# Three guarded branches in a four-layer transformer, merged into one at the end that reruns the network

**Trace summary.** How to read it: one execution, slowest core, us unless ns; L and a number is a source line. 1 busy time by engine, 2 the same in 40 slices (tenths; PEclk the granted TensorE clock), 3 DMA queues, 4 the chain that set the end, 5 groups by cost and what they waited for, 6 DMA issues and landing times.

```text
span 2381.0 us, 32983 instructions
## 1 busy us (share of the span) xinstructions
PE 1984.1 (83%) x10639; PEld 1149.8 (48%) x10639; DVE 1447.5 (61%) x3345; ACT 1249.5 (52%) x1870; POOL 205.5 (9%) x209
## 2 busy tenths in 40 slices
PE   6999999926799999999659999849928999945794
PEld 2555555526455555555422222238814555524673
DVE  3777777543777776777575443053476666677565
ACT  3555555412465555556349999723325555534442
POOL 0000000023000000000000000035300000002542
PEclk9999999958899999999869999959959999967897
DMA  9100000032000000000000000023110000011311
GB/s 221 1 1 1 1 0 0 1 119 78 7 1 3 2 2 2 2 0 1 4 7 1 1 0 1 2 88 93 45 42 2 1 2 0 1 61 36 89 41 51
DMA packets 75312, 60.13 MB, mean 25 GB/s; under 512 B 21664, under 2 KB 66992, under 8 KB 74800
## 3 DMA queue, kind: packets, MB, share of 16 engines
q1 hardware_dynamic: 69040, 45.74, 7.4%
q0 software_dynamic: 6144, 12.76, 1.6%
HBM read 36.01 MB, written 22.47 MB: 25 GB/s over the span
## 4 chain that ended last, share of the span: by engine, by line
PE 62%; issue 14%; DVE 10%; POOL 6%; ACT 5%; DMA 1%; DVEq 0%; ACTq 0%; SPq 0%; POOLq 0%
PE ot L1109 10%; PE s L681 5%; PE s L1085 5%; PE ot L692 5%; PE s L1087 5%; PE ot L2869 4%; PE s L2894 4%; PE mm L649 4%; PE mm L1122 4%; POOL f_rows L2047 3%; POOL sp_outs L2054 2%; ACT probs L2947 1%; DVE stats L297 1%; PE mm L1068 1%; PE mm L669 1%
## 5 line engine op out<-in xcount | busy, mean ns | idle before, releaser
L1198 ACT ACTIVATE probs<-s,zeros 128x1024 f32<-128x1024 f32 (+4 forms) x384 | 342.2, 922 | 320.2 <-PE s L1087 180.6
L1271 DVE TENSOR_TENSOR big_c<-big_c,probs 128x1024 f32<-128x1024 f32 (+4 forms) x288 | 258.0, 896 | 74.6 <-ACT probs L1198 62.1
L1109 PE MATMUL ot<-probs,big_c 128*64 128x512 f32 (+2 forms) x1280 | 302.9, 575 | 0.0
L2947 ACT ACTIVATE probs<-s,zeros 128x1024 f32<-128x1024 f32 x256 | 267.3, 1113 | 34.7 <-PE s L2894 33.0
L1085 PE MATMUL s<-a1d_q_rows,a1d_k_high 128*128 128x512 f32 (+3 forms) x384 | 159.3, 415 | 7.4 <-DVE a1d_x_lo L931 7.1
L681 PE MATMUL s<-q_ch,k_ch 128*128 128x512 f32 (+3 forms) x384 | 153.7, 500 | 0.0
L786 ACT ACTIVATE probs<-s,zeros,half 128x1024 f32<-128x1024 f32 (+7 forms) x128 | 106.7, 834 | 87.4 <-PE s L681 78.3
L2894 PE MATMUL s<-q_ch,k_ch 64*128 64x512 bf16 x512 | 143.3, 389 | 8.6 <-ACT probs L2947 6.7
L692 PE MATMUL ot<-probs 128*128 128x512 f32 (+3 forms) x384 | 148.5, 496 | 0.1
L1122 PEld LDWEIGHTS mm<-out_w,o_ch 128*128 128x128 f32 x768 | 98.1, 191 | 101.4 <-issue 76.5
L1087 PE MATMUL s<-a1d_q_rows,a1d_k_low 128*128 128x512 f32 (+3 forms) x384 | 142.7, 372 | 0.0
(11 more groups left out here) (363 smaller groups left out, 3685.4 us busy)
## 6 DMA issues: line engine op xcount, KB each, us to landing
f_w_raw<-in_f_w SPq DMA_DIRECT2D x16, 512.0 KB, 6.6
f_rows<-zero_row SPq DMA_DIRECT2D x4, 1518.0 KB, 14.0
f_rows_in<-f_rows SPq DMA_DIRECT2D x12, 396.0 KB, 4.8
f_raw<-in_f_w SPq DMA_DIRECT2D x8, 514.0 KB, 7.7
f_rows_in<-f_rows SPq DMA_DIRECT2D x8, 330.0 KB, 5.4
nrm<-sp_outs SPq DMA_DIRECT2D x4, 512.0 KB, 5.0
nrm_ch<-sp_outs SPq DMA_DIRECT2D x4, 512.0 KB, 4.7
wide_w<-in_a_wqkv SPq DMA_DIRECT2D x1, 1536.0 KB, 7.8
```

The costliest lines, as they stand in the source:

```text
L1109: ins = nc.tensor.matmul(ot[odd * DK:(odd + 1) * DK, a:z], v[:, b, k, h, :], probs[:, k % RING, a:z], start=(j == 0), stop=(k == last_key( ...
L1198: nc.scalar.activation(probs[:, k % RING, low:T], s[x][:, low:T], ACT.Exp, bias=zeros[:], scale=scale).then_inc(exp_done.sem, 1)
L1271: nc.vector.tensor_tensor(part, part, probs[:, k % RING, low_of(k):T], ALU.add).then_inc(summed.sem, 1)
L2947: nc.scalar.activation(probs[:, (k % 2) * G2 + h, :], s[i % 2][:], ACT.Exp, bias=zeros[:], scale=D2 ** -0.5).then_inc(exp_done.sem, 1)
```

**Timings so far.**

| what | before |
|---|---|
| median of 3 runs (lowest, highest) | 2379.36 us (2379.0, 2382.47) |
| the profiled execution's own time | 2383.11 us |
| its span, mean granted TensorE clock | 2381.0 us, 0.914 |
| busy PE, DVE, ACT, POOL | 1984.1, 1447.5, 1249.5, 205.5 us |
| instructions in the span | 32983 |

**Reference program.**

```python
x = _layernorm(x + _L0_attn_ref(x, ...), axis=-1)
x = _layernorm(x + _L0_ffn_ref(x, ...), axis=-1)
x = _layernorm(x + _L1_attn_ref(x, ...), axis=-1)
x = _layernorm(x + _L1_ffn_ref(x, ...), axis=-1)
x = _layernorm(x + _L2_attn_ref(x, ...), axis=-1)
...
x = _layernorm(x + _L3_attn_ref(x, ...), axis=-1)
x = _layernorm(x + _L3_ffn_ref(x, ...), axis=-1)
```

**Change tried.** The branches after a1, a2 and a3 go: in the first pass `otherwise` does nothing. `check` now only counts into a column of its own, and stands behind the next `post_norm`: after f1 for a1, after a2's own, and after a3's. `decide`, in f3 ahead of the last normalisation, sums the three counts and sets one flag. `once_more` adds, at the end of the program, ahead of the store, one branch on every engine, GpSimd too, whose body is the whole network a second time, with the general paths behind the direct ones and the semaphores cleared first; it is skipped when the flag is 0.

```diff
-        count = {"affine": 0, "norm": 0, "turned": 0, "flag": 0}
+        counts_at_first = {"affine": 0, "norm": 0, "turned": 0, "flag": 0, "entries": 0}
+        count = dict(counts_at_first)
+        again = {"pass": 0}
...
         def check(width):
+            n = count["flag"]
             count["flag"] += 1
-            n = count["flag"]
+            count["entries"] += P * width
             sums, good = rec_all[:, 0:width], half[:, 0:width]
             def vector(dve):
                 dve_step.done(dve, nc.vector.tensor_scalar(good, sums, 1.0 / SAFE, None, ALU.is_ge))
                 dve_step.done(dve, nc.vector.scalar_tensor_tensor(good, sums, SAFE, good, ALU.is_le, ALU.mult))
-                nc.vector.tensor_reduce(within[:, 0:1], good, AX.X, ALU.add).then_inc(counted, 1)
-                dve.wait_ge(counted, 2 * n)
-                nc.vector.tensor_scalar(flag[:], mm[0:1, 0:1], float(P * width), None, ALU.is_lt).then_inc(flag_ready, 1)
+                nc.vector.tensor_reduce(within[:, n:n + 1], good, AX.X, ALU.add).then_inc(counted, 1)
+            add(vector=vector)
+        def decide():
+            n, entries = count["flag"], count["entries"]
+            def vector(dve):
+                dve.wait_ge(counted, n + 1)
+                nc.vector.tensor_scalar(flag[:], mm[0:1, 0:1], float(entries), None, ALU.is_lt).then_inc(flag_ready, 1)
             def tensor(pe):
-                pe.wait_ge(counted, 2 * n - 1)
-                nc.tensor.matmul(mm[0:1, 0:1], within[:, 0:1], ones_f[:], start=True, stop=True).then_inc(counted, 1)
+                pe.wait_ge(counted, n)
+                for x in range(n):
+                    ins = nc.tensor.matmul(mm[0:1, 0:1], within[:, x:x + 1], ones_f[:], start=(x == 0), stop=(x == n - 1))
+                ins.then_inc(counted, 1)
             add(vector=vector, tensor=tensor)
@@ -485,46 +508,113 @@
         def otherwise(general):
-            n, at = count["flag"], len(stages)
+            if not again["pass"]:
+                return
+            over, cleared = shared_sem("over"), going_on("general_cleared", 1, 2)
+            def barrier(value, clear):
+                def goes_on(eng):
+                    eng.wait_ge(cleared.sem, cleared.here(0, value))
+                def sync(sp):
+                    sp.sem_inc(over, 1)
+                    goes_on(sp)
+                def tensor(pe):
+                    pe.drain().then_inc(over, 1)
+                    goes_on(pe)
+                    pe.drain()
+                def scalar(act):
+                    act.drain().then_inc(over, 1)
+                    goes_on(act)
+                    act.drain()
+                def vector(dve):
+                    dve.wait_ge(over, 3 * value)
+                    if clear:
+                        for x in shared_sems.values():
+                            dve.sem_clear(x)
+                    dve.drain().then_inc(cleared.sem, 1)
+                add(sync=sync, tensor=tensor, scalar=scalar, vector=vector)
+            barrier(1, False)
             general()
+            barrier(2, True)
+        def once_more(whole):
+            at = len(stages)
+            begin, end = sem("begin_again"), sem("all_at_end")
+            count.update(counts_at_first)
+            dve_step.turn(0, 0, 0)
+            counted_on = [f"sparse_{x}{h}" for x in ("sent", "returned") for h in range(B)]
+            for name, x in rises_so_far.items():
+                if name not in counted_on:
+                    x[1] = 0
+            again["pass"] = 1
+            whole()
             inner = stages[at:]
             del stages[at:]
-            def part(eng, engine, end):
-                eng.wait_ge(flag_ready, n)
+            def part(eng, engine, gate):
+                eng.wait_ge(flag_ready, 1)
                 with eng.If(eng.value_load(flag[:], min_val=0, max_val=1)):
+                    gate()
                     for stage in inner:
                         if engine in stage:
                             stage[engine](eng)
-                    end()
-            over = shared_sem("over")
             def sync(sp):
-                part(sp, "sync", lambda: sp.sem_inc(over, 1))
+                def gate():
+                    sp.wait_ge(end, 3)
+                    sp.sem_inc(end, 1)
+                    sp.wait_ge(begin, 1)
+                    sp.sem_inc(end, 1)
+                part(sp, "sync", gate)
             def tensor(pe):
-                part(pe, "tensor", lambda: pe.drain().then_inc(over, 1))
+                def gate():
+                    pe.drain().then_inc(end, 1)
+                    pe.wait_ge(begin, 1)
+                    pe.drain()
+                part(pe, "tensor", gate)
             def scalar(act):
-                part(act, "scalar", lambda: act.drain().then_inc(over, 1))
+                def gate():
+                    act.wait_ge(end, 1)
+                    act.drain().then_inc(end, 1)
+                    act.wait_ge(begin, 1)
+                    act.drain()
+                part(act, "scalar", gate)
+            def pool(gp):
+                def gate():
+                    gp.wait_ge(end, 2)
+                    gp.drain().then_inc(end, 1)
+                    gp.wait_ge(begin, 1)
+                    gp.drain()
+                part(gp, "pool", gate)
             def vector(dve):
-                before = dve_step.base + dve_step.n
-                def clear():
-                    dve.wait_ge(over, 3)
-                    for x in shared_sems.values():
-                        dve.sem_clear(x)
-                part(dve, "vector", clear)
-                with dve.Else():
-                    dve.sem_inc(dve_step.sem, dve_step.base + dve_step.n - before)
-            add(sync=sync, tensor=tensor, scalar=scalar, vector=vector)
+                def gate():
+                    dve_step.turn(0, 0, 0)
+                    dve.wait_ge(end, 4)
+                    for name, x in sems.items():
+                        if x is not begin and name not in counted_on:
+                            dve.sem_clear(x)
+                    dve.sem_inc(begin, 1)
+                part(dve, "vector", gate)
+            add(sync=sync, tensor=tensor, scalar=scalar, vector=vector, pool=pool)
...
             free = norm_ready, count["norm"] - NT
             attention_64_direct("a1", H1, True, False, x_ch[:], ("nrm_ch", "nrm"), start_res, free)
-            check(H1 * NT)
             otherwise(lambda: attention_64("a1", H1, True, False, x_ch, start_res))
         def attention_3():
@@ -1661,10 +1750,10 @@
             norm_twice(res, nrm, affine[0], affine[1], keep=x_tok)
             turn(nrm, nrm_ch, back=2 * NT)
             attention_64_direct("a3", H3, False, True, nrm_ch[:], ("nrm", "x_ch"), start_res, free)
-            check(H3 * NT)
             otherwise(lambda: attention_64("a3", H3, False, True, nrm_ch, start_res))
             affine_norm(res, res, affine[2], affine[3], plus=x_tok)
             post_norm()
+            check(H3 * NT)
...
             sparse_experts("f3", True, choose, weigh, (norm_ready, count["norm"]), gate_over)
+            if not again["pass"]:
+                decide()
             norm(res, x_tok)
         def ffn_1():
@@ -2665,6 +2756,7 @@
             gain, shift = affine_of("f1", 2)
             norm_twice(res, res, gain, shift)
             post_norm()
+            check(H1 * NT)
         def attention_2():
@@ -3217,20 +3309,29 @@
             prepare()
             without_maxima()
-            check(2 * TURNS * NI)
             otherwise(with_maxima)
+            add(tensor=lambda pe: pe.wait_ge(sems["a2f_o_normed"], 4 * TURNS))
             turn(o_tok, nrm_ch, loaded=True)
             add(tensor=project, vector=add_out)
             post_norm()
+            check(2 * TURNS * NI)
         layer_of = {"a0": attention_0, "a1": attention_1, "a2": attention_2, "a3": attention_3,
                     "f0": ffn_0, "f1": ffn_1, "f2": ffn_2, "f3": ffn_3}
-        start()
-        for name in layers:
-            layer_of[name]()
-
+        def whole():
+
+            for x in (affine_free, tokens_split, route_loaded):
+                x.clear()
+            affine_free.update({0: 0, 4 * D: 0})
+            start()
+            for name in layers:
+                layer_of[name]()
+
+        whole()
+        n_last = count["norm"]
         stored = sem("stored")
-        n_last = count["norm"]
+        once_more(whole)
+        assert count["norm"] == n_last
         def store(sp):
             sp.wait_ge(norm_ready, n_last)
```

More of the change, by code:

```diff
@@ L109, in sb, with alloc_over @@
             return ctx.enter_context(nc.sbuf_tensor(name, shape, dt))
+        views, sems = {}, {}
         def over(name, base, column, shape, dt=F32R):
+            if name not in views:
+                views[name] = alloc_over(name, base, column, shape, dt)
+            return views[name]
+        def alloc_over(name, base, column, shape, dt):
```

(18 more changed lines are left out.)

**Forecast.** TensorE's matmuls fill most of the kernel, but three stops lie on the path of the end. Their 18.1 us, less up to 1.2 for counts and some 0.2 for the decision, gave about 16.5 net: 2363 us, 2355 to 2369.

**Outcome.** Change in run time: -0.77%.

The kernel takes 2361.97 us after the change (median of 4 runs, 2360.72 to 2364.26), against 2380.57 us before (4 runs, 2379.0 to 2382.47): a ratio of 0.9923, 95% interval 0.9905 to 0.994, 18.6 us less. The profiled execution after the change took 2361.22 us.

The account below looks back on a forecast made before the run.

Parts of the forecast that it names:

- The gap is the whole stop and nearly all of it goes: At three mid-program layer ends: gaps of 6.36, 6.34 and 5.40 us, summing to 18.1 us, nearly all expected to go.
- The third gap: After the third layer: 5.40 us, of it 1.2 us count and flag, 4.07 us after the flag without a VectorE instruction.
- The last branch costs nothing, since the output's store covers it: Program end: VectorE's remaining branch, 4.1 us from about 2375.5, ends at 2379.7, covered by the store in a 2381.0 span.
- The moved counts come back with up to 1.2 us, the decision with 0.2: Counts moved behind normalisations hide in VectorE's waits, except ahead of the last network: up to 1.2 us; merged decision some 0.2.
- the clock: Matmul stretches: shifted work meets lower granted clocks, losing some 1% of the span, ending near 2390 us; slower given 0.03.

**Why the prediction came close, and where it missed.**

The kernel took 2361.97 us where 2363 was predicted, with 16.5 us of gain against 18.6 measured. Main cause: three stops on the path of the end are gone. Each held a count, a flag, a register load and a taken branch over a long path that is never used, while nothing else ran. They were 6.36, 6.34 and 5.40 us long and are now 0.03, 0.06 and 0.03; 17.98 us went in the profiled executions, whose spans differ by 21.8 us.

- "The gap is the whole stop and nearly all of it goes": right. The largest part of the second and the third stop was the far jump: with the skipped bodies emptied and the count, the flag and the branch kept, the engines went on 0.9 to 1.0 us behind the flag instead of 4.1 to 4.7, these two gaps fell to 2.64 and 2.24 us, and the kernel took 2372.57 us against 2379.17. With no branch at all, but the flag and its load, it took 2371.85 us. What stays of the gaps then is the count, the flag and the load. (The third gap was split a little wrong: count and flag take 1.34 us up to the flag's end, not 1.2, which is up to its start; the sum doesn't change.) After the first layer the same stop also held back a load of affine rows that the next step needs; it kept that gap at 5.65 us when the jump was short.
- "The last branch costs nothing, since the output's store covers it": this step failed. It was taken as 4.1 us behind the last normalisation, ending ahead of the store. The span ended 6.82 us behind the store's issue instead of 5.45, and with the last branch left out 5.43: 1.4 us are its price. VectorE, from the load of the flag to its first step behind the branch, took 6.5 us, and came there 1.0 us after SyncE had passed the landed store. That this jump was longer because a whole network is skipped is not shown: TensorE's branch over that network took 3.91 us, over one attention path up to 3.89. The store's transfer was under way at the time, and took 5.3 us from issue to landing for 5.1; whether the two held each other up stays open.
- "The moved counts come back with up to 1.2 us, the decision with 0.2": the count was over-sized. Ahead of the last network the stretch grew by 0.24 us; ahead of the second attention the count lies in VectorE's wait for the projection. The flag instruction took 0.15 us; the whole stretch around it, from the last network's gate to the store's issue, scatters by 1.6 us over the profiled kernels, so that a cost of 0.2 us can't be read there.
- Not seen at all, in the sum: the clock. The forecast named granted clock only as the way to a slower kernel; it went the other way. After the second attention TensorE now stands idle for 0.73 us ahead of the transposes, its granted clock stays at 1.00 where it had been 0.50, and the stretch to the next statistics took 7.97 us for 10.86: 2.9 us. With idle time put in the branch's place, and no branch, it took 11.43 us. The branch isn't needed for it: before the change the clock had fallen to 0.50 within the count, ahead of the flag. Another 2.6 us of faster matmuls at the start of the second attention are not settled: that stretch took 10.90 to 13.54 us over the profiled kernels, without following the idle time ahead of it.

So the total came out nearer than its terms, and that is partly luck. In the profiled executions the terms don't cancel: the clock gave 2.9 us, perhaps 5.5, that the sum doesn't have, the counts took about 1.0 us less than allowed, the end took 1.4 us more, and 21.8 us went where 16.5 were forecast. The medians of a few runs each differ by 18.6 us, and by 17.2 against a later set of 19 runs of the kernel before. One unchanged stretch, from the statistics after the second attention to the last update of the third, took 548.05 to 551.66 us over the profiled kernels; a term under some 2 us is read from its own stretch, not from the total.

**What to carry to other kernels.**

A guard that is never taken is paid in full when every engine stops at it: price it as the whole gap between the last useful instruction and the next, and ask whether the jump is near (0.2 to 0.3 us here, over a few instructions) or far (3.4 to 4.0 us, over an attention path). Collect the verdicts off the path and branch once, at the end, with the unlikely path as a rerun (with these inputs it is never taken, so its own time is not measured); there, ask which engine reaches the branch last and whether the final store really outlasts it. Where a stop goes, look at the matmuls behind it as well: an idle time that is shortened can also keep TensorE's clock.

**What was not expected of the hardware.**

A skipped branch over a long body took 4.66 us on TensorE and 4.06 on VectorE behind the flag, with instruction packets in the DMA queues; over a body of a few instructions 0.97 and 0.91, without a packet in that time; with no branch 0.70 and 0.68. The far jump was no dearer over a whole network on TensorE, 3.91 us for 3.56 to 3.89 by the branch's own record; on VectorE, while the output was being stored, it took 5.6 us for 3.4. A stop of 2.64 us between VectorE's last division and TensorE's transposes, with one short matmul in it, was followed by transposes at a granted clock of 0.50, as was one of 8.3 us; a pause of 0.73 us was followed by 1.00. Before the change it had fallen ahead of the flag, within the count.
